# One static order of all engines' steps replaced by another, with its own places for the first and the last pair

**Profiler page.** One profiled execution on the slowest core, in us unless ns is written; L12 is line 12 of the kernel. 1 busy time (PEld: TensorE's weight loads), 2 busy tenths in 40 slices (PEclk: granted clock), 3 DMA queues, 4 the chain that ended last, 5 costly groups with the idle time before them and its releaser, 6 DMA issues.

```text
span 703.0 us, 16676 instructions
## 1 busy us (share of the span) xinstructions
PE 634.8 (90%) x5883; PEld 438.1 (62%) x5885; DVE 594.9 (85%) x687; ACT 474.4 (67%) x944; POOL 371.3 (53%) x677
## 2 busy tenths in 40 slices
PE   6897999999999999999999999999999999998891
PEld 4565666666666666766666676666667666665551
DVE  5889898889899998989899898989988898998901
ACT  2565668677776877777686777767776776767511
POOL 3143526455464656546455664555566455545464
PEclk8899999999999999999999999999999999999997
DMA  3100000000100101010000100000010001000001
GB/s 93 39 20 21 2 20 21 20 20 21 28 19 2 27 21 28 20 28 21 7 21 21 28 21 28 20 27 3 20 28 21 27 21 28 2 9 1 10 0 22
DMA packets 22345, 14.61 MB, mean 21 GB/s; under 512 B 11768, under 2 KB 22138, under 8 KB 22266
## 3 DMA queue, kind: packets, MB, share of 16 engines
q1 hardware_dynamic: 20902, 13.26, 7.0%
q10 hardware_dynamic: 1364, 0.30, 0.2%
HBM read 11.46 MB, written 2.10 MB: 19 GB/s over the span
## 4 chain that ended last, share of the span: by engine, by line
PE 68%; DVE 21%; ACT 5%; issue 4%; ACTq 1%; POOL 1%; DVEq 0%; POOLq 0%
PE main_ps L509 26%; DVE ext L872 20%; PE pool_ps L488 6%; PE pool_ps L500 5%; PE pool_ps L598 4%; PE pool_ps L549 4%; PE pool_ps L584 3%; PE pool_ps L458 3%; PE pool_ps L551 3%; PE pool_ps L550 3%; PE pool_ps L564 2%; PE pool_ps L571 2%; PE pool_ps L478 1%; ACT onehot L718 1%; ACT u_p L734 1%
## 5 line engine op out<-in xcount | busy, mean ns | idle before, releaser
L872 DVE TENSOR_TENSOR ext<-main_ps,ext 128x1024 f32<-128x1024 f32 x384 | 469.8, 1224 | 63.9 <-PE main_ps L509 51.7
L509 PE MATMUL main_ps<-onehot,tab_t 32*128 32x256 f32 x3328 | 243.8, 403 | 16.0 <-DVE ext L872 11.9
L509 PEld LDWEIGHTS main_ps<-onehot,tab_t 32*128 32x128 f32 x3328 | 149.8, 184 | 79.7 <-DVE ext L872 42.8
L718 ACT ACTIVATE onehot<-pool_ps,mbias 128x512 f32<-128x512 f32 (+1 forms) x224 | 142.9, 653 | 39.3 <-PE pool_ps L500 39.1
L500 PE MATMUL pool_ps<-adjt_all,match 128*128 128x256 bf16 x448 | 83.7, 280 | 8.7 <-ACT onehot L718 4.1
L488 PE MATMUL pool_ps<-ident,table 128*128 128x128 f32 x416 | 72.7, 288 | 20.8 <-ACT n_parts L761 10.9
L669 ACT ACTIVATE tab_t<-pool_ps 128x512 f32<-128x512 f32 (+1 forms) x128 | 65.8, 520 | 35.3 <-PE pool_ps L488 35.2
L488 PEld LDWEIGHTS pool_ps<-ident,table 128*128 128x128 f32 x416 | 46.2, 141 | 54.4 <-ACT onehot L718 18.9
L884 DVE TENSOR_TENSOR table<-table,c_val 128x104 f32<-128x104 f32 (+3 forms) x128 | 74.6, 583 | 5.3 <-ACT c_val L669 4.5
L500 PEld LDWEIGHTS pool_ps<-adjt_all,match 128*128 128x128 bf16 x448 | 30.2, 98 | 50.5 <-issue 21.1
L1147 POOL TENSOR_TENSOR r_h<-n_parts,rz 128x256 f32<-128x256 f32 x16 | 11.8, 737 | 82.6 <-ACT n_parts L761 82.6
(11 more groups left out here) (134 smaller groups left out, 1010.4 us busy)
## 6 DMA issues: line engine op xcount, KB each, us to landing
adj_f<-in_adj_tr SPq DMA_DIRECT2D x32, 256.0 KB, 3.1
x_t<-in_x_tr SPq DMA_DIRECT2D x32, 64.0 KB, 2.1
out<-y_out SPq DMA_DIRECT2D x16, 128.0 KB, 3.0
match<-in_match SPq DMA_DIRECT2D x1, 448.0 KB, 4.4
w_ext<-in_w_post ACTq DMA_DIRECT2D x2, 48.0 KB
w_ms<-in_w_post ACTq DMA_DIRECT2D x2, 48.0 KB
ident<-in_ident SPq DMA_DIRECT2D x1, 64.0 KB
w_sum<-in_w_post ACTq DMA_DIRECT2D x1, 48.0 KB
```

Of the source, the lines that this page charges most:

```text
L509: return pe.matmul(main_ps[:, at:at + N], tab_t[b][rows, i * P:(i + 1) * P], onehot[i // 2][rows, t * N:(t + 1) * N], start=True, stop=True)
L718: act.activation(onehot[d][:, 0:n], pool_ps[:, c:c + n], ACT.Relu, bias=mbias[:]).then_inc(emptied, 1)
L872: dve.tensor_tensor(ext[b][:], main_ps[:, c:c + 2 * BANK], ext[b][:], ALU.max).then_inc(folded, 1)
```

**Old kernel.**

- time, median of 3: 706.8 us (703.68 to 708.16)
- the profiled execution's own time: 705.08 us
- its span: 703.0 us
- PE busy: 634.8 us, 90%
- DVE busy: 594.9 us, 85%
- ACT busy: 474.4 us, 67%
- POOL busy: 371.3 us, 53%
- chain that ended last: PE 68%, DVE 21%, ACT 5%, issue 4%

**Task.**

```python
h_mod = einsum('bnme,ed->bnmd', concat([h_i, h_j]), W_pre) + b_pre   # each pair of nodes
mean, var = sums of h_mod and h_mod**2 over the neighbours / degree
std = sqrt(var + EPS)
mx = max(where(adj > 0, h_mod, -1e9), axis=2); mn = min(...)         # over 256 neighbours
m = concat([mean, mx, mn, std]); m_all = concat([m, m * amp(deg), m * att(deg)])
x = layernorm(x + concat([x, m_all]) @ W_post + b_post)
m = relu(relu(x @ W1 + b1) @ W2 + b2); msg = relu(adj @ m)
r, z, n = gates of (msg @ W_ih + b_ih, x @ W_hh + b_hh)
x = layernorm(x + (1 - z) * n + z * x)
```

**Modification.** No instruction is added or taken away. Each step has three places now, for a middle pair, the first and the last, and an engine's whole list of steps is sorted by them. The middle places are new too. The step that gets a PSUM bank of the two comes from that order as before. On SyncE, the three small loads of bias rows with their wait stand ahead of the first step of pair 2, and no longer ahead of the steps of pair 1. In the tables, a step is (name, graph of the pair, part), and the three numbers are (middle, first, last).

```diff
-SPAN, DEPTH = 40.0, 7
+SPAN = 40.0
 POOL_STEPS = {
-    ("V", 0, 0): 23.066, ("SQ", 0, 0): 34.829, ("M", 0, 0): 36.132, ("V", 1, 0): 41.972, ("M", 0, 2): 43.701,
-    ("M", 0, 3): 44.948, ("M", 0, 4): 49.259, ("TP", 0, 0): 50.443, ("M", 0, 1): 52.018, ("TP", 0, 1): 52.859,
-    ("TP", 0, 2): 57.492, ("TP", 0, 3): 58.126, ("M", 1, 0): 60.128, ("SQ", 1, 0): 64.559, ("M", 1, 2): 66.365,
...
-    ("HT", 0, 0): 118.649, ("M1", 0, 0): 122.361, ("M2", 0, 0): 124.785, ("MSG", 0, 0): 128.435,
-    ("GB", 0, 0): 131.516, ("GA", 0, 0): 134.179,
+    ("V", 0, 0): (-537.47, -554.84, -536.90), ("SQ", 0, 0): (-530.10, -541.34, -527.86), ("V", 1, 0): (-527.63, -534.23, -522.06),
+    ("M", 0, 0): (-524.87, -543.23, -524.16), ("TP", 0, 0): (-522.12, -531.91, -521.55), ("M", 0, 2): (-520.72, -517.32, -506.49),
+    ("M", 0, 1): (-519.49, -538.44, -518.75), ("M", 0, 5): (-517.45, -505.99, -499.84), ("TP", 0, 1): (-516.95, -515.76, -519.76),
+    ("M", 0, 6): (-516.71, -519.80, -512.89), ("M", 1, 0): (-514.00, -518.13, -502.18), ("M", 0, 4): (-507.61, -524.83, -514.38),
+    ("M", 0, 3): (-506.34, -520.20, -520.93), ("TP", 1, 0): (-505.60, -500.83, -506.12),
...
+    ("M2", 0, 0): (-443.28, -445.34, -451.22), ("MSG", 0, 0): (-440.13, -440.02, -424.11),
+    ("GA", 0, 0): (-431.08, -432.81, -415.06), ("GB", 0, 0): (-429.66, -428.41, -402.30),
 }
 SELECT_STEPS = {
-    ("SELECT", 0, 0): 52.514, ("SELECT", 0, 1): 55.078, ("SELECT", 0, 2): 59.683, ("SELECT", 0, 3): 64.240,
...
+    ("SELECT", 0, 0): (-515.26, -520.89, -511.75), ("SELECT", 0, 1): (-510.68, -516.02, -509.47),
+    ("SELECT", 0, 2): (-507.56, -508.49, -505.05), ("SELECT", 0, 3): (-505.06, -504.54, -500.45),
...
 VECTOR_STEPS = {
-    ("TABLE", 0, 1): 37.260, ("TABLE", 0, 2): 40.078, ("TABLE", 0, 3): 44.427, ("TABLE", 0, 4): 55.073,
-    ("TABLE", 1, 1): 62.355, ("TABLE", 1, 2): 64.003, ("TABLE", 1, 3): 65.692, ("TABLE", 1, 4): 66.756,
-    ("FOLD", 0, 1): 68.472, ("FOLD", 0, 2): 69.239, ("FOLD", 0, 3): 69.828, ("FOLD", 0, 4): 70.642,
...
+    ("TABLE", 0, 1): (-538.06, -578.83, -534.22), ("TABLE", 0, 2): (-535.54, -533.85, -530.91),
+    ("TABLE", 0, 3): (-532.08, -532.80, -527.73), ("TABLE", 0, 4): (-530.25, -531.65, -525.29),
+    ("TABLE", 1, 1): (-520.88, -525.28, -522.93), ("TABLE", 1, 2): (-518.53, -522.90, -513.12),
+    ("TABLE", 1, 3): (-517.46, -520.77, -512.77), ("FOLD", 0, 1): (-511.80, -515.26, -504.10),
+    ("FOLD", 0, 2): (-511.14, -513.61, -503.16), ("TABLE", 1, 4): (-510.13, -518.28, -504.34),
...
-def due(place, j):
-
-    full = sorted(place, key=lambda n: place[n] % SPAN)
-    return [(n, Pair(j - int(place[n] // SPAN))) for n in full if 0 <= j - int(place[n] // SPAN) < NPAIR]
...
+def in_order(steps):
+
+    def place(n, j):
+        middle, first_, last_ = steps[n]
+        return SPAN * j + (first_ if j == 0 else last_ if j == NPAIR - 1 else middle)
+
+    pairs = [(n, j) for j in range(NPAIR) for n in steps]
+    return [(n, Pair(j)) for n, j in sorted(pairs, key=lambda p: place(*p))]
...
-            pair(PAIRS[0])
-            sp.wait_ge(v_pre, BIAS_ROWS)
-            for part in range(3):
-                sp.dma_start(b_parts[part:part + 1, :], b_row[:, part, :]).then_inc(bias_ld, 16)
-            for j in PAIRS[1:]:
-                pair(j)
+            parts_due = True
+            for (name, b, _), q in in_order(SYNC_STEPS):
+                if parts_due and q.j == 2:
+                    sp.wait_ge(v_pre, BIAS_ROWS)
+                    for part in range(3):
+                        sp.dma_start(b_parts[part:part + 1, :], b_row[:, part, :]).then_inc(bias_ld, 16)
+                    parts_due = False
```

More of the change, by code:

```diff
@@ L67 @@
 BANK, OTHER_BANKS = 512, 2
-SPAN, DEPTH = 40.0, 7
+SPAN = 40.0
 POOL_STEPS = {
[8 rows of a table removed]
[15 rows of a table added]
 }
 SELECT_STEPS = {
-    ("SELECT", 0, 0): 52.514, ("SELECT", 0, 1): 55.078, ("SELECT", 0, 2): 59.683, ("SELECT", 0, 3): 64.240,
-    ("SELECT", 0, 4): 67.212, ("SELECT", 0, 5): 68.687, ("SELECT", 0, 6): 70.381, ("SELECT", 0, 7): 74.025,
-    ("SELECT", 0, 8): 76.238, ("SELECT", 0, 9): 79.674, ("SELECT", 0, 10): 82.687, ("SELECT", 0, 11): 85.251,
-    ("SELECT", 0, 12): 89.612,
+    ("SELECT", 0, 0): (-515.26, -520.89, -511.75), ("SELECT", 0, 1): (-510.68, -516.02, -509.47),
+    ("SELECT", 0, 2): (-507.56, -508.49, -505.05), ("SELECT", 0, 3): (-505.06, -504.54, -500.45),
+    ("SELECT", 0, 4): (-501.94, -502.45, -494.64), ("SELECT", 0, 5): (-500.90, -499.64, -491.79),
+    ("SELECT", 0, 6): (-494.98, -496.09, -489.39), ("SELECT", 0, 7): (-490.53, -492.21, -483.35),
+    ("SELECT", 0, 8): (-488.85, -488.14, -480.25), ("SELECT", 0, 9): (-487.29, -486.83, -475.41),
+    ("SELECT", 0, 10): (-483.66, -484.31, -472.34), ("SELECT", 0, 11): (-481.54, -479.53, -470.69),
+    ("SELECT", 0, 12): (-479.08, -478.20, -465.07),
@@ L84 @@
 }
 ACT_STEPS = {
-    ("FIRST", 0, 0): 52.322, ("STD", 0, 0): 60.042, ("FIRST", 1, 0): 73.443, ("STD", 1, 0): 75.640,
-    ("LOG", 0, 0): 79.784, ("SQH", 0, 0): 105.547, ("NEW", 0, 0): 143.559, ("SQO", 0, 0): 194.749,
+    ("FIRST", 0, 0): (-516.27, -523.80, -512.26), ("STD", 0, 0): (-506.94, -508.72, -493.22),
+    ("FIRST", 1, 0): (-492.69, -496.36, -487.53), ("STD", 1, 0): (-489.79, -483.37, -479.55),
+    ("LOG", 0, 0): (-486.28, -482.31, -473.51), ("SQH", 0, 0): (-461.64, -458.98, -455.09),
@@ L88 @@
+    ("NEW", 0, 0): (-423.66, -424.41, -338.01), ("SQO", 0, 0): (-359.64, -359.12, -328.95),
 }
 VECTOR_STEPS = {
-    ("TABLE", 0, 1): 37.260, ("TABLE", 0, 2): 40.078, ("TABLE", 0, 3): 44.427, ("TABLE", 0, 4): 55.073,
-    ("TABLE", 1, 1): 62.355, ("TABLE", 1, 2): 64.003, ("TABLE", 1, 3): 65.692, ("TABLE", 1, 4): 66.756,
-    ("FOLD", 0, 1): 68.472, ("FOLD", 0, 2): 69.239, ("FOLD", 0, 3): 69.828, ("FOLD", 0, 4): 70.642,
-    ("FOLD", 0, 5): 71.487, ("FOLD", 0, 6): 71.993, ("FOLD", 0, 7): 72.132, ("FOLD", 0, 8): 72.134,
@@ L94 @@
[L94 to L98, removed]
@@ L99 @@
-    ("VARH", 0, 0): 123.104, ("CENTRE", 0, 0): 180.901, ("CENTRE", 0, 1): 199.076, ("VARO", 0, 0): 211.564,
+    ("TABLE", 0, 1): (-538.06, -578.83, -534.22), ("TABLE", 0, 2): (-535.54, -533.85, -530.91),
[3 more added lines that the diff above has]
+    ("FOLD", 0, 2): (-511.14, -513.61, -503.16), ("TABLE", 1, 4): (-510.13, -518.28, -504.34),
@@ new lines @@
+    ("FOLD", 0, 3): (-508.54, -509.81, -500.97), ("FOLD", 0, 4): (-507.28, -505.42, -500.71),
+    ("FOLD", 0, 5): (-505.95, -505.06, -499.98), ("FOLD", 0, 6): (-503.87, -504.74, -499.82),
+    ("FOLD", 0, 7): (-503.71, -502.02, -497.85), ("FOLD", 0, 8): (-502.30, -500.17, -496.31),
+    ("FOLD", 0, 9): (-502.26, -499.89, -494.14), ("FOLD", 0, 10): (-502.04, -499.82, -490.54),
+    ("FOLD", 0, 11): (-498.73, -499.36, -490.50), ("FOLD", 0, 12): (-498.45, -498.98, -488.82),
+    ("EXT", 0, 0): (-497.05, -497.89, -487.91), ("FOLD", 1, 1): (-495.88, -495.02, -487.16),
@@ new lines @@
+    ("FOLD", 1, 2): (-495.06, -494.14, -485.47), ("FOLD", 1, 3): (-494.40, -493.71, -485.24),
+    ("EXT", 0, 1): (-492.90, -473.95, -465.19), ("FOLD", 1, 4): (-490.87, -493.39, -485.12),
+    ("FOLD", 1, 5): (-489.16, -492.93, -476.08), ("FOLD", 1, 6): (-484.37, -485.16, -475.51),
+    ("FOLD", 1, 7): (-483.29, -484.01, -474.74), ("FOLD", 1, 8): (-481.79, -482.80, -474.15),
+    ("FOLD", 1, 9): (-479.49, -480.35, -466.90), ("FOLD", 1, 10): (-479.11, -478.43, -462.74),
+    ("FOLD", 1, 11): (-479.10, -477.72, -462.21), ("FOLD", 1, 12): (-477.97, -475.92, -461.51),
@@ L100 @@
+    ("EXT", 1, 0): (-474.30, -472.05, -453.33), ("EXT", 1, 1): (-470.25, -470.32, -453.11),
+    ("VARH", 0, 0): (-458.58, -460.77, -438.56), ("CENTRE", 0, 0): (-387.93, -383.59, -359.67),
+    ("CENTRE", 0, 1): (-368.50, -365.86, -338.86), ("VARO", 0, 0): (-353.76, -356.48, -304.53),
 }
 GPSIMD_STEPS = {
-    ("NARROW", 0, 0): 0.439, ("NARROW", 1, 0): 28.226, ("STAT", 0, 0): 33.962, ("STAT", 0, 1): 56.137,
-    ("STAT", 1, 0): 68.133, ("STAT", 1, 1): 69.951, ("RATT", 0, 0): 84.002, ("AMP", 0, 0): 92.114,
@@ L104 @@
[L104 to L107, removed]
+    ("NARROW", 0, 0): (-542.31, -559.64, -541.45), ("NARROW", 1, 0): (-522.37, -510.26, -515.07),
+    ("STAT", 0, 0): (-519.11, -516.71, -519.31), ("STAT", 0, 1): (-507.76, -512.12, -492.54),
@@ new lines @@
+    ("STAT", 1, 0): (-490.35, -503.90, -472.93), ("STAT", 1, 1): (-483.97, -496.60, -471.28),
+    ("RATT", 0, 0): (-482.71, -465.40, -468.96), ("AMP", 0, 0): (-460.31, -472.35, -461.55),
+    ("YPART", 0, 0): (-459.69, -464.10, -456.25), ("ATT", 0, 0): (-457.42, -451.64, -459.33),
[3 rows of a table added]
+    ("NARG", 0, 0): (-423.65, -432.08, -393.62), ("MINUS", 0, 0): (-407.81, -407.01, -370.87),
+    ("PLUS", 0, 0): (-407.66, -407.55, -351.17), ("ZPART", 0, 0): (-391.12, -391.61, -348.01),
+    ("YO", 0, 0): (-390.98, -389.18, -321.75), ("ROOTO", 0, 0): (-349.23, -350.16, -317.90),
@@ L108 @@
+    ("OUT", 0, 0): (-343.93, -337.95, -297.40),
 }
 SYNC_STEPS = {
```

(36 more changed lines are left out.)

**Forecast.** The prediction took TensorE to bound the kernel in the middle pairs, so that only its idle time could be won. Its terms summed to 706.8 - 11 - 2 = 694 us, with 0 us at the end; range 677 to 711 us.

**Outcome.** Run time went down by 2.4%.

The changed kernel takes 689.17 us in the median (688.13 to 690.4) against 707.48 us in the kernel before, timed beside it: the ratio is 0.976, with a 95% interval of 0.973 to 0.980. The profiled execution's span fell from 703.0 to 686.2 us, by 16.8 us.

The account below looks back on a forecast made before the run.

Parts of the forecast that it names:

- The step that TensorE bounds the kernel in the middle pairs: Middle pairs: TensorE, busy 37.84 of 40 us, is the limit; a new order can win only its 2.2 us standing still.
- The step that GA, a burst, GB and matches behind one another take away the 8.1 us of the gates' bank: Middle pairs, 200 to 600 us: the new order should remove the 8.1 us that table transposes wait for the gates' bank.
- The term of a third of 34 us, 11 us, for the middle pairs: 600 us of full stream: of at most 34 us of TensorE waits, a third, 11 us, is gained.
- The term of 2 us in the first 40 us: First 40 us: earlier matches, second V and pair 1 loads gain 2 us, estimated from VectorE's 11 idle us.
- The term of 0 us at the end: Last extrema to close, 36.5 us: a serial chain that no engine's order shortens, so 0 us gained.
- The rival, that tables between folds make the kernel slower: Middle pairs: late folds make TensorE's bursts wait 0.7 us more per pair, about 718 us; slower by over 1%: chance 0.18.

**Why the prediction was right in its direction and time, and half right in its mechanism.**

**The main cause.** The middle order makes a pair 1.34 us shorter (40.64 to 39.30 us), and that is the gain: with the middle places given to the first and last pair as well, the time was 688.0 us against 689.2 us. It is a joint gain of two things. One is the place of VectorE's four tables of the second graph, which now stand between folds. The other is the new order of all other steps, in which TensorE's waits for matches and transposes fell from 18.8 to 2.6 us in 400 us. Each was tried without the other:

| period of a pair, us (time) | second graph's tables side by side | spread between folds |
|---|---|---|
| old order of the other steps | 40.64 (before, 707.5) | 40.67 (705.2) |
| new order of the other steps | 40.56 (705.6) | 39.30 (changed kernel, 689.2) |

TensorE and VectorE hand each other three PSUM slots. In the new order, tables side by side keep VectorE from folding for 2.35 us, and TensorE's next burst waits 1.52 us for a slot. That burst comes 1.27 us later in the pair than in the changed kernel, and the pair is 1.26 us longer. So the removed bank waits come back as burst waits (19.3 us in 400 us instead of 7.8). In the old order the tables, with the steps that close the graph among them, stood where VectorE had little to fold, and moving them away only left it waiting there.

It is shown that both are needed. It is not shown which part of the new order makes the spread tables pay. The shorter bank waits are a candidate, but with the gates' 8.1 us taken out of the old order a pair still took 40.62 us. The old order with shorter bank waits and spread tables together was not run, and the new places of the bursts, of VectorE's other steps, of GpSimd's and of SyncE's steps are not told apart.

**The step that TensorE bounds the kernel in the middle pairs.** Half right. It was the busier engine (37.84 against 35.79 us of 40), but the busy share named the wrong limit: with TensorE's bank waits gone and the second graph's tables side by side, the time stayed at 705.6 us. Nor was its idle time all that could be won: with the same instructions its busy time by the profile, from 200 to 560 us, fell from 38.3 to 38.0 us a pair (U's product with the extrema from 351 to 326 ns in the mean).

**The step that GA, a burst, GB and matches behind one another take away the 8.1 us of the gates' bank.** The wait did go. The reading behind it was not exact: in the trace the waiting transposes (at 425.20 us) stand in front of GA, behind GB, a match and a burst, and not right behind GA. And taking the wait out of the old order by itself, with GB moved to directly in front of GA, left 707.6 us against 704.7 us of the kernel before beside it: the 8.1 us were not a term that could be added. A table load of ScalarE stands in front of that eviction. It took 1.28 us from 423.20 us, and the eviction followed at 424.49 us. The Trainium skill, page "ScalarE: Activation LUTs", section "What ACT_TABLE_LOAD costs", states 1283 ns for the load, and a drain of about 1380 ns beside it. The trace agrees on the load. It shows no such drain: the step before had ended at 422.70 us, and the 0.50 us up to the load were a wait for a matmul.

**The term of a third of 34 us, 11 us, for the middle pairs.** It was sized too small. The stretch from pair 0 to pair 14 lost 15.1 us; the waits of bursts, matches and transposes went from 22.8 to 7.8 + 0.0 + 2.6 = 10.4 us, so by a bit over a half and not a third.

**The term of 2 us in the first 40 us.** The first pair ended 2.9 us earlier in the trace. Yet the special places of the first and the last pair together were worth nothing: with the middle order in both, the first pair ended at 63.50 us instead of 58.70 us, but the stretch from there to the last pair's extrema was 4.4 us shorter, and the whole kernel took the same time.

**The term of 0 us at the end.** The tail behind the last extrema got 1.0 us longer, 37.5 instead of 36.5 us; why is open. The last pair's own order had no term at all, and it seems to cost: from pair 14 to pair 15 the changed kernel takes 38.9 us, before 38.7 us, and with the middle order in the first and last pair 36.5 us. The three measured terms, -2.9 - 15.1 + 1.2, are the 16.8 us of the spans.

**The rival, that tables between folds make the kernel slower.** This failed, and with the sign turned: in the new order it is the tables between folds that hold the gain. With the second graph's four side by side the kernel took 705.6 us, with all side by side in the middle pairs 712.8 us. The effect it feared is there, but small: the bursts' waits grew from 4.0 to 7.8 us in 400 us, about 0.4 us a pair. What the step left out is that tables side by side make the bursts wait longer still (19.3 us). It does hold in the old order for the extrema: with them moved behind two folds as well, the kernel took 742.0 us, because U waited 16.6 us for them in 400 us.

So the time was nearly met (694 against 689.2 us) through a main term that was real and too small, by a mechanism that was half of the true one.

**What to carry to other kernels.**

Where two engines hand buffers to each other and both are busy most of the time (here 90% and 85%), a wait taken off one of them need not be a gain to be added up: look whether the partner's steps let the freed time be used, and change both orders together, or expect the wait to reappear at the hand-over. A long step on one engine can also be a cover for another's eviction: a burst moved ahead of two table transposes here cost 1.9%; before one step is moved, look at what it hid. And a 2 x 2 of runs (each order with and without the other) shows whether two changes add up or need each other, which a list of waits, read one by one, did not show here.

**What the runs showed of the hardware.**

A GpSimd multiplication of 128x256, `r_h`, took 727 ns in the median before and 1595 ns in the changed kernel. The changed kernel's timeline has what ran beside it, and above that a case the other way round:

```profile
410.62 0.72 POOL L1184 TENSOR_TENSOR y_o<-z_part,h_plus_n 128x256 f32<-128x256 f32 x1
410.66 0.92 DVE L909 TENSOR_TENSOR table<-table,c_val 128x208 f32<-128x208 f32 x1
...
416.78 1.02 DVE L909 TENSOR_TENSOR table<-table,c_val 128x832 f32<-128x832 f32 x1
416.79 1.60 POOL L1171 TENSOR_TENSOR r_h<-n_parts,rz 128x256 f32<-128x256 f32 x1 [1.13 <-ACT n_parts L787]
```

The multiplication `r_h` begins 0.01 us behind a table step of VectorE and ends at 418.39 us, 0.59 us behind that step's end at 417.80 us. In the run with the second graph's tables side by side its median is 729 ns again. In the first two rows the table step comes second, 0.04 us behind a GpSimd step, and takes 0.92 us; steps of this shape took 372 ns in the mean before (200 to 600 us) and 640 ns in the changed kernel. So in both cases the one that came second got longer. The Trainium skill, page "SBUF — State Buffer", section "Who interferes with whom", says that a VectorE instruction with two SBUF inputs contends with a GpSimd instruction that reads SBUF, and that issue order decides who blocks. The trace agrees: the table steps have two SBUF inputs, and in the rows the second one is longer by 0.87 us (`r_h`) and 0.55 us (the table step). Spreading tables has this price on both engines: VectorE's table steps took 83.6 us in all instead of 74.6 us, and GpSimd was busy for 388 instead of 371 us, for which it had time.

The granted clock differs between runs in the first 60 us. With the middle order for all pairs it was 0.64 of full speed from 20 to 40 us, a mix of the two levels 1.2 and 2.4 GHz, against 1.00 in the changed kernel; its windows are these:

```profile
0.00:20.00 20.00, 14.65 (x53) 8.81 (x54) 11.16 (x41) 7.07 (x21) 8.75 (x18) 0.76 0.41 114
20.00:40.00 20.00, 18.07 (x140) 11.27 (x139) 14.56 (x23) 9.33 (x16) 2.69 (x8) 0.64 0.09 27
```

TensorE was busy for 14.65 us of the 20 us ahead of that, against 15.35 us in the changed kernel. How much of the 4.8 us between the two kernels in the first pair is the clock and how much the order is not told apart.

The time of single executions goes with the clock. In the runs of the kernel before beside the experiments, those with a mean granted clock of 0.967 or 0.968 took 711.0 to 714.0 us, and those with 0.983 or 0.984 took 702.8 to 705.2 us. It is not the gain: the changed kernel's four executions all had 0.979 and took 688.1 to 690.4 us, and those of the kernel before with 0.979 took 705.8 to 708.0 us.
